# Low-rank adapter folded into eight full weights: one attention and mixture-of-experts layer on one core

## The chip, the cores and the metric

The kernel runs on one core of a Trainium2 chip. The metric is device time in microseconds of one execution. The time before is 573.34 us, the median of 3 runs (570.86 to 573.74).

## The reference

16 batches of 128 tokens with 256 features go through attention, whose input is first projected by a weight with a low-rank adapter chosen per batch, and then through a routed feed-forward layer.

```python
def cond(x, W, A, Bm, scalings, adapter_idx):        # x: [16, 128, 256], 8 adapters, rank 16
    H = einsum('btd,od->bto', x, W)
    xa = einsum('btd,brd->btr', x, A[adapter_idx])
    delta = einsum('btr,bor->bto', xa, Bm[adapter_idx])
    return H + delta * scalings[adapter_idx][:, None, None]

x = x + attn(cond(x, ...), Wq, bq, Wk, bk, Wv, bv, Wo, bo)      # causal, 16 heads of 16
x = x + ffn(cond2(x, itok_B_0_15, W2, b2), router, experts)     # cond2: one of 16 weights a batch;
                                                                # ffn: 16 experts, 4 for each token
```

## The kernel before

All data is float32. Each engine has its own program, and semaphores order them. Names of the form `x_ready` count results in PSUM, and `x_done` counts results copied out of it.

**Batches.** Step `i` of a loop that every engine runs (from -1 to 15) works on three batches: attention of batch `i` (`attn`), the projections of batch `i+1` (`proj`) and the tail of batch `i-1` (`tail`: normalising, output weight, routing). Steps 3 to 12 of the PE and SP programs are a hardware loop of two steps a turn, the others are written out.

The order of PE's work in a step is written by hand: scores of head groups 1 to 3, `p_xa` (the low-rank first product, 2 matmuls), `t_wo` (output weight), `transp(i,0)`, `p_h` (6 matmuls: 4 with the weight `WT`, 2 with the adapter's second factor `BT`), `t_x1T`, `pv(i,0)`, `p_qk` with the key weight (from here on K), `transp(i,1)`, `t_w2`, `p_qk` with the query weight (Q), `pv(i,1)`, and so on to `scores(i+1,0)`. `t_wo`, `p_h`, K, Q and the value product share one PSUM bank, `M[1]`, so each waits until the one before it was copied out: `p_h` waits for `x1_out` (VectorE adds the residual to what `t_wo` left there).

VectorE copies `xa` out with the adapter's scale (`xa_out`, between the row maximum of group 1 and the mask of group 2), masks the scores and takes row maxima, copies the attention outputs (`evac`), and does the routing. ScalarE does the exponentials and copies `hT`, `kT`, `qT` out of `M[1]`; `hT` comes after the first two exponentials of group 2. GpSimd expands the keys per head (`mask_k` into `kM`) and scatters the routed rows.

**Loads.** SP issues all direct loads on one hardware queue. `early(b)` loads `xT` and the adapter's two factors `AT` and `BT`, and waits until the product `h` two batches before is done; `expert(e)` loads one expert's weights (768 KB) and biases (384 KB) into `We` and `be`, one expert in each step 0 to 15; `late(b)` loads what the tail needs. Before the loop SP also issues a store of zeros over `more_rows` (2176 KB). In step 15 `load(0)` fetches the first 8 tiles of sorted rows.

**Tiles.** After the batches, 79 tiles of 128 routed rows go through `xt` (transpose), `gate_up`, the gated product and `down`, each with its expert's weights out of `We`. The first `gate_up` waits until all 16 experts are there.

Of the kernel before, what the change touches and what calls it, by code (L numbers as in the profile page):

```python
# [6 lines left out]
I32 = mybir.dt.int32  # L7
U32 = mybir.dt.uint32
ALU = mybir.AluOpType
# [3 lines left out]
B = 16  # L13
S = 128
H = 256
C = H // 128
# [4 lines left out]
CH = NH // C  # L21
RANK = 16
E = 16
D = 256
# [7 lines left out]
BE = 2 * D + H  # L32
TCOLS = E * RT
XW = H + 1 + E
RING = 8
# [12 lines left out]
def adaln_attn_moe(nc: bass.Bass, a, out):  # L48

    ctx = ExitStack()  # L50
    with ctx:
        def sb(name, shape, dt=F32):
            return ctx.enter_context(nc.sbuf_tensor(name, shape, dt))
# [4 lines left out]
        def sem(name):  # L58
            return ctx.enter_context(nc.semaphore(name))
# [7 lines left out]

        small = sb("small", [128, 128 + 2 * E + CH + 2 * C + C * E + 1 + B])
        at = [0]

        def part(width):
            at[0] += width
            return small[:, at[0] - width:at[0]]
# [8 lines left out]
        tile_id = part(1)  # L82
        token_of = part(B)
        patterns = sb("patterns", [128, (GH + 2) * 128], BF16)
        causal = patterns[:, 0:GH * 128]
# [19 lines left out]
        xa = sb("xa", [RANK, S])  # L105
        hT = sb("hT", [128, C, S])
# [48 lines left out]

        plan = BT[0][0:1, 0:2 * PLAN_COLS + E].bitcast(I32)
# [8 lines left out]
        def halves(t):  # L165
# [26 lines left out]
        s_rest = sem("other_constants_loaded")  # L192
        s_idx = sem("idx_loaded")
        s_early = [sem(f"early_loaded{i}") for i in range(2)]
        s_late = [sem(f"late_loaded{i}") for i in range(2)]
# [3 lines left out]
        s_tinit = sem("spare_tile_stored")  # L199
        names = ("xa_ready xa_done h_ready h_done q_ready q_done k_ready k_done v_ready v_done scores_ready "  # L200
                 "km_done mask_done max_done exp_done pt_ready pt_done pv_ready evac_done sum_done rinv_done rspread_done rinvT_ready oT_done "
# [78 lines left out]
        def _(sp):  # L280
            sp.dma_start(idx[:, :], a["idx"]).then_inc(s_idx, 16)

            def early(b, par, half):

                wait(sp, z["h_ready"], b - 1)
                sp.dma_start(xT[par][:], a["xT"][bass.ds(b, 1)].rearrange("o p c t -> (o p) c t")).then_inc(s_early[par], 16)
                if isinstance(b, int) and b == 0:

                    sp.dma_start(WT[:], a["WT"]).then_inc(s_first, 16)
                    sp.dma_start(small[:], a["small"]).then_inc(s_first, 16)  # L290
                    sp.wait_ge(s_idx, 16)
                ad = sp.value_load(idx[0:1, bass.ds(b, 1)], min_val=0, max_val=7)
                sp.dma_start(AT[par][:], a["AT"][bass.ds(ad, 1)].rearrange("o p c r -> (o p) c r")).then_inc(s_early[par], 16)
                sp.dma_start(BT[par][:], a["BT"][bass.ds(ad, 1)].rearrange("o r h -> (o r) h")).then_inc(s_early[par], 16)

# [41 lines left out]
            def pad_behind(lo, hi):  # L337
# [120 lines left out]
        def _(pe):  # L458
# [4 lines left out]

            def linger(i, first=0):

                if isinstance(i, int) and i == -1:
                    keep_busy(first, onesb, causal)

            def first_tiles(i):
# [15 lines left out]
            def t_x1T(b, par):  # L485
                wait(pe, z["x1_done"], b + 1)
                wait(pe, z["xa_done"], b + 1)
# [32 lines left out]

            def p_xa(b, par, half):
                wait(pe, s_early[par], (half + 1) * 48)
                wait(pe, z["lg_done"], b - 2)
                wait(pe, z["oT_done"], b - 1)
                for c in range(C):
                    m = pe.matmul(M[0][0:RANK, 0:S], AT[par][:, c, :], xT[par][:, c, :], start=(c == 0), stop=(c == C - 1))
                m.then_inc(z["xa_ready"], 1)

            def p_h(b, par):
                wait(pe, z["xa_done"], b + 1)  # L530
# [116 lines left out]
            def step(i, par, half):  # L647
# [3 lines left out]
                q, qh = 1 - par, (half + 1 if par else half)  # L651
                th = half if par else half - 1
                if attn:
                    scores(i, 1)
# [7 lines left out]
                if first_tiles(i):  # L662
# [6 lines left out]
                    m.then_inc(s_planrow, 1)  # L669
                if proj:  # L670
                    p_xa(i + 1, q, qh)
                    if isinstance(i, int) and i == -1:
                        keep_busy(3, zeros[:, 0:128], zeros)
                if isinstance(i, int) and i == 1:
# [3 lines left out]
                if attn:  # L678
                    transp(i, 0)
                if proj:  # L680
                    p_h(i + 1, q)
# [4 lines left out]
                if isinstance(i, int) and i == -1:  # L686
                    pe.wait_ge(s_wk, 32)
                linger(i, first=3)
                if proj:
                    wait(pe, z["h_done"], i + 2)  # L690
                    p_qk(i + 1, WkT, "k_ready")
                    linger(i, first=4)
                if attn:
# [5 lines left out]
                if proj:  # L699
                    wait(pe, z["k_done"], i + 2)  # L700
                    p_qk(i + 1, WqT, "q_ready")
                    linger(i, first=4)
                if attn:
# [203 lines left out]
        def _(dve):  # L907
# [66 lines left out]

            def xa_out(b, par, half):
                wait(dve, z["xa_ready"], b + 1)
                wait(dve, s_early[par], (half + 1) * 48)
                wait(dve, z["h_ready"], b)
                dve.tensor_scalar(out=xa[:], in0=M[0][0:RANK, 0:S], scalar1=BT[par][:, H:H + 1], scalar2=None, op0=ALU.mult)\
                    .then_inc(z["xa_done"], 1)  # L980

            def v_out(b, par):
# [174 lines left out]
            def step(i, par, half):  # L1157
# [12 lines left out]
                if first_tiles(i):  # L1170
# [4 lines left out]
                    assert n[0] == PLAN1  # L1175
                if proj:
                    xa_out(i + 1, q, qh)
                if attn:
# [209 lines left out]
```

## Time and profile before

| | |
|---|---|
| median of the runs | 573.34 us |
| profiled execution | 573.35 us, span 571.5 us |
| PE busy | 522.5 us (91%) |
| VectorE busy | 415.2 us (73%) |
| ScalarE busy | 253.7 us (44%) |
| GpSimd busy | 261.3 us (46%) |
| granted PE clock, mean | 0.969 of 2.4 GHz |

The time of an execution is its span (first to last instruction) and about 1.8 us around it. Times inside the program count from the span's start. An engine's busy share says how much it worked, not who waited for whom; that is read from the instructions in order of time. PE's matmuls overlap in the pipeline, so what one group costs is read from its start to the start of the next.

### The profile page before, as it was taken

To read this page: it belongs to the slowest core of one execution; us is meant where nothing else is said; L and a number is where in the kernel's file an instruction comes from. 1 tells how busy PE (TensorE), PEld (TensorE's weight loads), DVE (VectorE), ACT (ScalarE), POOL (GpSimd) and SP (SyncE) were. 2 spreads that over 40 slices of the span, in tenths; PEclk is the share of its full clock that TensorE was granted. 3 is DMA by queue.
4 is the path that set the end of the run, shared out by engine and by line. 5 is a ranking of instruction groups with operands and counts; after the bars stand their busy time and mean duration, and the time that the engine had idled before them with its cause. 6 is when DMAs were issued, how large, how long until landed. Compare 5 with 4: busy or idle time off the path is not lost. (4 is left out here: it accounts for less than half of the span.)

```text
span 571.5 us, 11594 instructions
## 1 busy us (share of the span) xinstructions
PE 522.5 (91%) x2774; PEld 339.7 (59%) x2776; DVE 415.2 (73%) x1139; ACT 253.7 (44%) x820; POOL 261.3 (46%) x196
## 2 busy tenths in 40 slices
PE   9999999999999999998988979799999999999900
PEld 4666666776666776665554546466666666666500
DVE  0668877777877777788776858678888888788812
ACT  2665565666565666554634313233333333333300
POOL 1411555444455544455326455354545555455520
PEclk9999999999999999999999989999999999999965
DMA  6914554344554444554405484745555555555469
GB/s 208 322 75 141 180 170 125 125 152 149 179 179 133 130 134 149 171 169 160 129 29 99 68 199 68 165 63 86 90 94 93 80 93 95 89 84 93 56 160 309
DMA packets 55166, 75.60 MB, mean 132 GB/s; under 512 B 8530, under 2 KB 45906, under 8 KB 54866
## 3 DMA queue, kind: packets, MB, share of 16 engines
q1 hardware_dynamic: 40690, 55.96, 32.9%
q0 software_dynamic: 14448, 19.31, 19.9%
q8 instruction: 12, 0.20, 0.1%
q14 instruction: 16, 0.13, 0.1%
HBM read 49.39 MB, written 28.23 MB: 136 GB/s over the span
## 5 line engine op out<-in xcount | busy, mean ns | idle before, releaser
L601 PE MATMUL bank<-We,xT 128*128 x316 | 149.8, 596 | 0.0
L410 POOL TENSOR_TENSOR kM<-kT,small 128x1024 f32<-128x1024 f32 x32 | 60.0, 1896 | 130.5 <-ACT kT L809 130.5
L796 ACT ACTIVATE P<-P,nmax 128x128 f32<-128x128 f32 x256 | 92.1, 393 | 47.4 <-DVE nmax L927 47.2
L643 PE MATMUL bank<-We,PT 128*128 x316 | 83.6, 388 | 3.0 <-ACT PT L833 2.6
L415 POOL DMA_INDIRECT x_sorted<-x,slot_row x64 | 63.9, 998 | 39.1 <-DVE x L1044 22.2
L601 PEld LDWEIGHTS bank<-We,xT 128*128 128x128 f32 x316 | 54.4, 192 | 37.9 <-issue 37.8
L823 ACT ACTIVATE xT<-bank 128x256 f32<-128x256 f32 x79 | 30.3, 383 | 93.1 <-PE bank L594 93.1
L559 PE MATMUL bank<-kM,qT 128*128 128x512 f32 x128 | 64.9, 612 | 0.0
L643 PEld LDWEIGHTS bank<-We,PT 128*128 128x128 f32 x316 | 54.7, 192 | 9.9 <-issue 5.6
L803 ACT ACTIVATE PT<-bank 128x512 f32<-128x512 f32 x64 | 37.9, 592 | 29.5 <-PE bank L566 28.7
L442 POOL DMA_INDIRECT out_rows<-WqT,kM x20 | 31.9, 1594 | 34.0 <-DVE WqT L1066 29.8
L442 POOL DMA_INDIRECT out_rows<-WoT,kM x20 | 31.9, 1597 | 32.7 <-DVE WoT L1066 27.6
L594 PEld LDWEIGHTS bank<-small,kM 128*128 128x128 f32 x140 | 19.4, 142 | 44.6 <-issue 31.9
L927 DVE TENSOR_REDUCE nmax<-P 128x4 f32<-128x512 f32 x64 | 43.8, 684 | 1.7
L442 POOL DMA_INDIRECT more_rows<-WqT,kM x20 | 31.5, 1574 | 27.5 <-DVE WqT L1066 24.2
L922 DVE TENSOR_TENSOR P<-bank,patterns 128x512 f32<-128x512 f32 x64 | 43.2, 676 | 0.4 <-PE bank L559 0.4
L1050 DVE TENSOR_TENSOR WT<-bank,be 128x512 f32<-128x512 f32 x40 | 27.6, 690 | 18.9 <-PE bank L601 16.8
L576 PE MATMUL bank<-PT,vpad 128*32 128x128 f32 x512 | 40.4, 279 | 0.2 <-ACT PT L803 0.2
L566 PE MATMUL bank<-small,P 128*128 128x128 f32 x256 | 39.5, 277 | 0.1
L594 PE MATMUL bank<-small,kM 128*128 128x128 f32 x140 | 27.2, 276 | 9.7 <-DMA kM<-x_sorted 9.7
L1050 DVE TENSOR_TENSOR WvT<-bank,be 128x512 f32<-128x512 f32 x39 | 26.9, 689 | 10.7 <-PE bank L601 10.6
L828 ACT ACTIVATE PT<-WT 128x256 f32<-128x256 f32 x40 | 16.7, 416 | 39.1 <-DVE WT L1055 39.1
(144 smaller groups left out, 903.9 us busy)
## 6 DMA issues: line engine op xcount, KB each, us to landing
We<-in_experts SPq DMA_DIRECT2D x16, 768.0 KB, 5.3
kM<-x_sorted SPq DMA_DIRECT2D x70, 136.5 KB, 2.6
be<-in_expert_biases SPq DMA_DIRECT2D x16, 384.0 KB, 6.4
W<-in_W SPq DMA_DIRECT2D x16, 256.0 KB
x_sorted<-in_pad_tile SPq DMA_DIRECT2D x17, 136.5 KB, 3.5
more_rows<-xb SPq DMA_DIRECT2D x1, 2176.0 KB, 9.1
xT<-in_xT SPq DMA_DIRECT2D x16, 128.0 KB
xrow<-in_x SPq DMA_DIRECT2D x16, 128.0 KB
```

The source lines that it names most:

```text
L410: pool.tensor_tensor(out=kM[:, c], in0=kT[:, c, :].unsqueeze(1).broadcast_to([128, CH, S]), in1=kmask[:].unsqueeze(2).broadcast_to([128, C ...
L415: pool.indirect_dma_start(out=x_sorted, out_offset=bass.IndirectOffsetOnAxis(ap=slot_row[bp][:, j:j + 1], axis=0), in_=x2[bp][:], in_offse ...
L442: pool.indirect_dma_start(out=(out, more_rows)[t % ACCS], out_offset=bass.IndirectOffsetOnAxis(ap=xg[t % RING][:, H:H + 1].bitcast(I32), a ...
L559: pe.matmul(SC[g][:], qT[:, c, :], kM[:, c, n:n + GH, :].rearrange("p e t -> p (e t)"), start=True, stop=True).then_inc(z["scores_ready"], 1)
L576: m = pe.matmul(PB[g % 2][at_row:at_row + 2 * HD, 0:S], v, PT[g % 2][:, n, :], start=(n % 2 == 0), stop=(n % 2 == 1))
L594: m = pe.transpose(XTB[par][:, c * 128:(c + 1) * 128], xg[slot][:, c * 128:(c + 1) * 128], ident[:])
L601: return pe.matmul(GU[par][:], xgT[par][:, c * 128:(c + 1) * 128], We[:, bass.ds(e * WE + c * 2 * D, 2 * D)], start=(c == 0), stop=(c == C ...
L643: m = pe.matmul(YB[par][:, 0:H], hhT[par][:, c * 128:(c + 1) * 128], We[:, bass.ds(e * WE + (C * 2 * D + c * H), H)], start=(c == 0), stop ...
L796: m = act.activation(P[:, g, n, :], P[:, g, n, :], ACT.Exp, bias=nmax[:, g, n:n + 1], accum_out=summed)
L922: dve.tensor_tensor(out=P[:, g], in0=SC[g][:].rearrange("q (h t) -> q h t", h=GH), in1=causal.rearrange("q (h t) -> q h t", h=GH), op=ALU. ...
L927: dve.tensor_reduce(out=nmax[:, g], in_=P[:, g], axis=AX.X, op=ALU.max, negate=True).then_inc(z["max_done"], 1)
L1050: dve.tensor_tensor(out=g2, in0=GU[par][:], in1=be[:, bass.ds(e * BE, 2 * D)], op=ALU.add)\
```

## The change

Before the loop, PE forms the product of the two factors for all 8 adapters, VectorE scales each and adds `WT`, and the eight full weights `Wa` (4096 elements of each partition) stand in the part of `We` that belongs to experts 13 to 15. From batch 1 on, `p_h` is 4 matmuls with a full weight `Wb`, which SP copies from `Wa` within SBUF (256 KB a batch); `p_xa`, `xa_out` and the loads of `AT` and `BT` are left for batch 0 alone. Both factors of all adapters are loaded in front of the key weight (384 KB). `Wb` has two buffers, one of them is `WT`. Experts 13 to 15 are loaded together in step 14, behind the last `p_h`. The bursts of matmuls that only kept PE busy in step -1 (`linger`) are gone.

```diff
+HELD = 3
-        AT = [sb(f"AT{i}", [128, C, RANK]) for i in range(2)]
-        BT = [sb(f"BT{i}", [RANK, H + 1]) for i in range(2)]
+        AT = sb("AT", [128, C, RANK])
+        Wb = [WT, sb("Wb1", [128, C, H])]
+        BT = sb("BT", [RANK, H + 1])
+        Wa = We[:, (E - HELD) * WE:(E - HELD) * WE + ADS * C * H]
+        xa = oT[0:RANK, 0, :]
+        lora_A = We[:, 0:H]
+        lora_B = We[:, H:3 * H].rearrange("p (j h) -> p j h", j=2)
...
+                    sp.dma_start(lora_A, a["lora_A"]).then_inc(s_adapters, 16)
+                    sp.dma_start(lora_B, a["lora_B"]).then_inc(s_adapters, 16)
+
+            def adapted(b, par):
+                ad = sp.value_load(idx[0:1, bass.ds(b, 1)], min_val=0, max_val=ADS - 1)
+                sp.dma_start(Wb[par][:].rearrange("p c h -> p (c h)"), Wa[:, bass.ds(ad * (C * H), C * H)]).then_inc(s_wb[par], 16)
...
+            sp.wait_ge(z["wa_done"], ADS)
+            adapted(1, 1)
+
             def step(i, par, half):
                 if within(i, 2):
                     early(i + 2, par, half + 1)
-                if within(i, 0, E):
+                    adapted(i + 2, par)
+                if within(i, 0, E - HELD):
                     expert(i)
...
+                if isinstance(i, int) and i == B - 2:
+                    sp.wait_ge(z["h_ready"], B)
+                    for e in range(E - HELD, E):
+                        expert(e)
...
+            def adapters(first):
+
+                pe.wait_ge(s_adapters, 32)
+                for n in range(4):
+                    wait(pe, z["wa_done"], first + n - 5)
+                for c in range(C):
+                    for n in range(4):
+                        rows = slice(n * PAIR, (n + 1) * PAIR)
+                        m = pe.matmul(bank[(first + n) % 6][:, c * H:(c + 1) * H], lora_A[rows, c * 128:(c + 1) * 128],
+                                      lora_B[rows, first // 4, :], start=True, stop=True)
+                        if c == C - 1:
+                            m.then_inc(z["wa_ready"], 1)
+
+            def p_h(b, par, half):
+                wait(pe, s_early[par], (half + 1) * 16)
+                wait(pe, s_wb[par], (half + par) * 16)
                 wait(pe, z["x1_done"], b - 1)
                 wait(pe, z["v_done"], b)
                 for k in range(C):
-                    dst = M[1][:, k * S:(k + 1) * S]
                     for c in range(C):
-                        pe.matmul(dst, WT[:, c, k * 128:(k + 1) * 128], xT[par][:, c, :], start=(c == 0), stop=False)
-                    m = pe.matmul(dst, BT[par][:, k * 128:(k + 1) * 128], xa[:], start=False, stop=True)
+                        m = pe.matmul(M[1][:, k * S:(k + 1) * S], Wb[par][:, c, k * 128:(k + 1) * 128],
+                                      xT[par][:, c, :], start=(c == 0), stop=(c == C - 1))
                 m.then_inc(z["h_ready"], 1)
...
+                if isinstance(b, int) and b == 0:
+                    pe.wait_ge(z["wa_done"], ADS)
                 pe.matmul(SC[g][:], qT[:, c, :], kM[:, c, n:n + GH, :].rearrange("p e t -> p (e t)"),
...
+                if first:
+                    first_h()
+                    adapters(0)
+                if proj and not first:
+                    p_h(i + 1, q, qh)
...
+            def adapted():
+
+                for n in range(ADS):
+                    a_n = n % 4 * 2 + n // 4
+                    dve.wait_ge(z["wa_ready"], n + 1)
+                    dve.scalar_tensor_tensor(out=Wa[:, a_n * C * H:(a_n + 1) * C * H], in0=bank[n % 6][:], scalar=scalings[:, a_n:a_n + 1],
+                                             in1=WT[:].rearrange("p c h -> p (c h)"), op0=ALU.mult, op1=ALU.add)\
+                        .then_inc(z["wa_done"], 1)
```

`adapters(4)` stands behind K of step -1. Two places show how the instructions move.

PE, from the last scores of batch 1 to the transpose of `x1` in step 1, before (L526 is `p_xa`, L482 `t_wo`, L566 `transp`, L536 and L537 `p_h`, L489 `t_x1T`):

```order
L559 MATMUL bank<-kM,qT 128x512 x2
L526 MATMUL bank<-xT,AT 16x128 x2
L482 MATMUL bank<-WoT,oT 128x256 x2
L566 MATMUL bank<-small,P 128x128 x4
L536 MATMUL bank<-xT,WT 128x128 x2
L537 MATMUL bank<-xa,BT 128x128
L536 MATMUL bank<-xT,WT 128x128 x2
L537 MATMUL bank<-xa,BT 128x128
L489 MATMUL bank<-small,x_0 128x128 x2
```

The same place in the changed kernel (L502 is `t_wo`, L608 `transp`, L576 `p_h`, L508 `t_x1T`):

```order
L601 MATMUL bank<-kM,qT 128x512 x2
L502 MATMUL bank<-WoT,oT 128x256 x2
L608 MATMUL bank<-small,P 128x128 x4
L576 MATMUL bank<-xT,WT 128x128 x4
L508 MATMUL bank<-small,x_0 128x128 x2
```

Four of PE's eight matmuls of `p_xa` and `p_h` are gone; `t_wo` follows the scores directly. `p_h` keeps its wait for `x1_out` and gets one for the copy.

SP, the changed kernel, from the end of the loads of step -1 into step 0 (TENSOR_LOAD reads the adapter's number for the copy, L311):

```order
L344 DMA more_rows<-xb 128x17x256
L310 TENSOR_LOAD idx
...
L311 DMA Wb<-We 128x512
L297 DMA xT<-in_xT 128x256
...
L311 DMA WT<-We 128x512
L327 DMA We<-in_experts 128x1536
```

The copy for batch 1 is issued behind the store of zeros over `more_rows`; before, batch 1's loads stood ahead of that store.

## Rows read from the trace of the kernel before

**Rows 1.** The page: busy time and share of the span.

```profile
PE 522.5 (91%) x2774; PEld 339.7 (59%) x2776; DVE 415.2 (73%) x1139; ACT 253.7 (44%) x820; POOL 261.3 (46%) x196
```

**Rows 2.** Instructions in order of time, PE, one step: start, duration, line, records.

```profile
150.73 0.61 PE L526 MATMUL bank<-xT,AT 128*16 128x128 f32 x4
151.27 1.13 PE L482 MATMUL bank<-WoT,oT 128*128 128x256 f32 x4
152.24 0.60 PE L566 MATMUL bank<-small,P 128*128 128x128 f32 x4
152.97 0.68 PE L536 MATMUL bank<-xT,WT 128*128 128x128 f32 x4
...
155.05 0.44 PE L489 MATMUL bank<-small,x 128*128 128x128 f32 x2
...
155.97 1.16 PE L543 MATMUL bank<-hT,WkT 128*128 128x128 f32 x8
156.97 0.60 PE L566 MATMUL bank<-small,P 128*128 128x128 f32 x4
...
159.26 0.63 PE L576 MATMUL bank<-PT,vpad 128*32 128x128 f32 x8
```

**Rows 3.** The same view, VectorE, from that step into the next.

```profile
150.87 0.69 DVE L927 TENSOR_REDUCE nmax<-P 128x4 f32<-128x512 f32 x1
151.47 0.33 DVE L979 TENSOR_SCALAR xa<-bank,BT 16x128 f32<-16x128 f32 x1
151.73 0.67 DVE L922 TENSOR_TENSOR P<-bank,patterns 128x512 f32<-128x512 f32 x1
152.44 0.42 DVE L966 TENSOR_TENSOR x<-bank,xb 128x256 f32<-128x256 f32 x1
...
159.94 0.29 DVE L953 COPY oT<-bank 64x128 f32<-64x128 f32 x1 [1.04 <-PE bank L576]
...
167.64 0.69 DVE L927 TENSOR_REDUCE nmax<-P 128x4 f32<-128x512 f32 x1
```

**Rows 4.** The same view, ScalarE, that step.

```profile
151.59 0.40 ACT L796 ACTIVATE P<-P,nmax 128x128 f32<-128x128 f32 x1 [0.95 <-DVE nmax L927]
...
153.62 0.68 ACT L796 ACTIVATE P<-P,nmax 128x128 f32<-128x128 f32 x2
155.15 0.38 ACT L787 ACTIVATE hT<-bank 128x256 f32<-128x256 f32 x1 [0.85 <-PE bank L537]
```

**Rows 5.** The same view, PE: `p_h` of batches 1, 2 and 15.

```profile
19.66 0.61 PE L536 MATMUL bank<-xT,WT 128*128 128x128 f32 x4
...
35.19 0.68 PE L536 MATMUL bank<-xT,WT 128*128 128x128 f32 x4
...
254.13 0.68 PE L536 MATMUL bank<-xT,WT 128*128 128x128 f32 x4 [0.28 <-issue]
```

**Rows 6.** VectorE later: the nearest operation to the scaled add.

```profile
297.00 0.48 DVE L1066 SCALAR_TENSOR_TENSOR WqT<-be,kM,bank 128x256 f32<-128x256 f32 x1 [0.46 <-PE bank L643]
```

**Rows 7.** The same view, ScalarE in step -1; then SP's issue of the zero store.

```profile
9.74 0.38 ACT L787 ACTIVATE hT<-bank 128x256 f32<-128x256 f32 x1 [4.77 <-PE bank L537]
...
12.67 0.43 SPq L327 DMA_DIRECT2D more_rows<-xb  x1
```

**Rows 8.** DMA issues: count, KB each, median us from issue to landing.

```profile
more_rows<-xb SPq DMA_DIRECT2D x1, 2176.0 KB, 9.1
```

**Rows 9.** Busy us by stretch, PE first; last PE clock, DMA share, GB/s.

```profile
267.00:268.00 1.00, 0.00 (x0) 0.00 (x0) 0.93 (x5) 0.00 (x0) 0.97 (x2) 1.00 1.03 409
...
270.00:271.00 1.00, 1.00 (x2) 0.10 (x1) 0.97 (x5) 1.00 (x5) 0.00 (x0) 0.50 0.77 301
...
262.00:278.00 16.00, 13.48 (x78) 7.61 (x76) 14.09 (x44) 8.38 (x30) 5.59 (x6) 0.89 0.63 192
```

**Rows 10.** The last expert's load (SP) and the first `gate_up` (PE), by time.

```profile
263.12 0.43 SPq L310 DMA_DIRECT2D We<-in_experts  x1
...
281.50 1.88 PE L601 MATMUL bank<-We,xT 128*128 x4
```

More of the change, by code:

```diff
@@ L22 @@
 RANK = 16
+ADS = 8
+PAIR = 2 * RANK
 E = 16
@@ L64, in adaln_attn_moe @@
         x_tiles = x_sorted.rearrange("(t p) w -> t p w", p=128)
-        small = sb("small", [128, 128 + 2 * E + CH + 2 * C + C * E + 1 + B])
+        small = sb("small", [128, 128 + 2 * E + CH + 2 * C + C * E + 1 + B + ADS])
         at = [0]
@@ L83, in adaln_attn_moe @@
         token_of = part(B)
+        scalings = part(ADS)
         patterns = sb("patterns", [128, (GH + 2) * 128], BF16)
@@ L193, in adaln_attn_moe @@
         s_idx = sem("idx_loaded")
+        s_lora = sem("first_adapter_loaded")
+        s_adapters = sem("all_adapters_loaded")
+        s_wb = [sem(f"adapted_weights_copied{i}") for i in range(2)]
         s_early = [sem(f"early_loaded{i}") for i in range(2)]
@@ L462, in keep_busy @@
                     pe.matmul(SC[0][:], left, right, start=True, stop=True)
-            def linger(i, first=0):
-                if isinstance(i, int) and i == -1:
-                    keep_busy(first, onesb, causal)
             def first_tiles(i):
@@ L519, in t_rank, with first_xa, first_h @@
                 pe.matmul(M[1][:, 0:E], onesb[:], selsum[:], start=False, stop=True).then_inc(z["rank_ready"], 1)
[L521 to L524, printed above, removed]
+            def first_xa():
+                pe.wait_ge(s_early[0], 16)
+                pe.wait_ge(s_lora, 32)
                 for c in range(C):
-                    m = pe.matmul(M[0][0:RANK, 0:S], AT[par][:, c, :], xT[par][:, c, :], start=(c == 0), stop=(c == C - 1))
+                    m = pe.matmul(M[0][0:RANK, 0:S], AT[:, c, :], xT[0][:, c, :], start=(c == 0), stop=(c == C - 1))
                 m.then_inc(z["xa_ready"], 1)
-            def p_h(b, par):
-                wait(pe, z["xa_done"], b + 1)
+            def first_h():
+                pe.wait_ge(z["xa_done"], 1)
+                for k in range(C):
+                    dst = M[1][:, k * S:(k + 1) * S]
+                    for c in range(C):
+                        pe.matmul(dst, WT[:, c, k * 128:(k + 1) * 128], xT[0][:, c, :], start=(c == 0), stop=False)
+                    m = pe.matmul(dst, BT[:, k * 128:(k + 1) * 128], xa, start=False, stop=True)
+                m.then_inc(z["h_ready"], 1)
+            def adapters(first):
+                pe.wait_ge(s_adapters, 32)
+                for n in range(4):
+                    wait(pe, z["wa_done"], first + n - 5)
+                for c in range(C):
+                    for n in range(4):
[7 more added lines that the diff above has]
+                wait(pe, s_wb[par], (half + par) * 16)
                 wait(pe, z["x1_done"], b - 1)
@@ L652, in step @@
                 th = half if par else half - 1
+                first = isinstance(i, int) and i == -1
                 if attn:
@@ L669, in step @@
                     m.then_inc(s_planrow, 1)
[L670 to L673, printed above, removed]
+                if first:
+                    first_xa()
+                    keep_busy(3, zeros[:, 0:128], zeros)
                 if isinstance(i, int) and i == 1:
@@ L679, in step @@
                     transp(i, 0)
-                if proj:
-                    p_h(i + 1, q)
+                if first:
+                    first_h()
+                    adapters(0)
+                if proj and not first:
+                    p_h(i + 1, q, qh)
                 if tail:
@@ L685, in step @@
                     pv(i, 0, par)
-                if isinstance(i, int) and i == -1:
+                if first:
                     pe.wait_ge(s_wk, 32)
-                linger(i, first=3)
                 if proj:
@@ L691, in step @@
                     p_qk(i + 1, WkT, "k_ready")
-                    linger(i, first=4)
+                if first:
+                    adapters(4)
                 if attn:
@@ L701, in step @@
                     p_qk(i + 1, WqT, "q_ready")
-                    linger(i, first=4)
                 if attn:
@@ L973, in x2_out, with first_xa_out @@
                 dve.tensor_tensor(out=x2[par][:, 0:H], in0=M[0][:, 0:H], in1=b2[par][:], op=ALU.add).then_inc(z["x2_done"], 1)
[L975 to L979, printed above, removed]
-                    .then_inc(z["xa_done"], 1)
+            def first_xa_out():
+                dve.wait_ge(z["xa_ready"], 1)
+                dve.wait_ge(s_lora, 32)
+                dve.tensor_scalar(out=xa, in0=M[0][0:RANK, 0:S], scalar1=BT[:, H:H + 1], scalar2=None, op0=ALU.mult)\
+                    .then_inc(z["xa_done"], 1)
+            def adapted():
[5 more added lines that the diff above has]
+                        .then_inc(z["wa_done"], 1)
             def v_out(b, par):
@@ L1175, in step @@
                     assert n[0] == PLAN1
-                if proj:
-                    xa_out(i + 1, q, qh)
+                if isinstance(i, int) and i == -1:
+                    first_xa_out()
+                    adapted()
                 if attn:
@@ L1373 @@
             p[:, None].astype(np.float32) - PLAN_AT,
-            p[:, None].astype(np.float32) + S * np.arange(B, dtype=np.float32)], -1),
+            p[:, None].astype(np.float32) + S * np.arange(B, dtype=np.float32),
+            np.tile(v["L0_cond_scalings"], (128, 1))], -1),
+        "lora_A": v["L0_cond_A"].reshape(ADS * RANK, H),
+        "lora_B": np.where(p[:, None, None] // RANK % 2 == np.arange(2)[:, None],
+                           v["L0_cond_Bm"].transpose(0, 2, 1).reshape(ADS * RANK, 1, H), np.float32(0)),
         "patterns": np.concatenate([np.tile(mask, (1, GH)), q < k, np.ones((128, 128))], -1).astype(bf),
```

12 lines of the change are left out of this document (5 added, 7 removed).

## The prediction

> **What bounds the kernel now.** The page comes first: PE is busy for 91% of the span and VectorE for 73% [rows 1]. Shares mix stages, so the next view is PE's instructions in order of time within one step [rows 2]. The reader is to see groups that start where the one before them leaves off, with one small hole: `transp` ends at 152.84 (152.24 + 0.60) and `p_h` starts at 152.97. VectorE's instructions of the same step show what `p_h` waited for: `x1_out` ends at 152.86 (152.44 + 0.42), 0.11 before [rows 3]. So a step is a round through several engines. VectorE's maximum of group 1 ends at 151.56, the mask of group 2 and `x1_out` follow until 152.86, PE runs from `p_h` at 152.97 to `pv(i,1)`, VectorE copies that out from 159.94 on, and works through to the next maximum of group 1, which ends at 168.33 [rows 2, 3]. That round takes 168.33 - 151.56 = 16.77 us. Over the 13 rounds from the `p_h` of batch 2 at 35.19 to that of batch 15 at 254.13 the mean is 16.84 [rows 5]. PE is nearly full, and VectorE beside it is in the chain.
>
> Behind the batches, 79 tiles follow in an order that the change leaves alone. Work saved in the batches is worth something if the first tiles can start earlier by as much.
>
> **The change, part by part.** The sum is made against the profiled execution, 573.35 us (span 571.5 and 1.85 around it), which is the median of the runs, 573.34.
>
> *`p_h` in a step.* It takes from 152.97 to 155.05, 2.08 us. Four matmuls of its shape without the adapter's are K: 155.97 to 156.97, 1.00 [rows 2]. So PE saves 1.08.
>
> *`p_xa`.* On PE it takes from 150.73 to 151.27, 0.54 [rows 2]. That lies ahead of `t_wo` and is not in the round through VectorE, whose mask stands before `x1_out` anyway. On VectorE `xa_out` costs from 151.47 to 151.73, 0.26 [rows 3], and that is in the round.
>
> *What ends last then.* Through VectorE the round would be 16.77 - 1.08 - 0.26 = 15.43. But K needs `hT`, and ScalarE makes it only after the exponentials of group 1, which start when the maximum is there (151.59), and two of group 2, which end at 154.30 (153.62 + 0.68). Before, ScalarE then waited 0.85 for `p_h` [rows 4]. Now it goes on: `hT` from 154.30 to 154.68, K at about 154.8 with 0.1 of signalling, instead of 155.97. So the round gets shorter by 1.17, not by 1.34, and is 15.60; ScalarE's exponentials are late next. PE alone would need 16.77 less 0.54, 1.08 and the hole of 0.13, that is 15.02. I take 15.60. There are 13 such rounds, and K of batch 15 in step 14 is the 14th: 14 x 1.17 = 16.4 saved.
>
> *The products for eight adapters.* 16 matmuls of 256 columns on 32 rows each. No row shows four of them side by side. `t_wo` has two of 256 columns in 0.97 (151.27 to 152.24) [rows 2], so a group of eight takes 3.9 one after the other, and 0.97 if four run at once. The eight scaled adds of 128x512 on VectorE: a sum of 256 columns with a scale takes 0.48 [rows 6], a plain one 0.42 with 256 and 0.67 with 512 [rows 3], so 0.73 each and 5.8 together (bounds 8 x 0.67 = 5.4 and 16 x 0.48 = 7.7). They start when `h` of batch 0 is done, at about 9.7 [rows 7], and the first products some 0.6 to 2.4 later. VectorE is done at about 16.3, or near 20 if the matmuls go one by one.
>
> *The first copy.* SP waits for these sums and then issues the copy of batch 1's weight, so at 16.5 to 20.5 with the reading of the adapter's number. Ahead of it in the queue stands the store of zeros: issued at 12.67, landed 9.1 later, at 21.8 [rows 7, 8]. The new loads are 384 KB and the dropped ones of batch 1 are 32 KB; at 409 GB/s [rows 9] the 352 KB put 0.9 on top, and the copy of 256 KB itself takes 0.6. `p_h` of batch 1 starts at about 23.5 instead of 19.66 [rows 5]: 3.8 lost. At the rate of the zero store, 2176 KB in 9.1 us, it would be 24.4. The queue thus hides the matmuls and sums above; without it they would set the start themselves, at 17 to 21. Step 0 then gives back 1.08 and 0.26 as above (ScalarE has long done its exponentials). Net 2.5 lost. The Trainium skill (DMA: Bandwidth & Descriptors, Queues, rings and completion order) says that on each DMA engine the descriptors of a queue are consumed in ring order. By that the copy stands behind the zeros, as taken here; if it could pass them it would land at 16.5 + 0.6, before `p_h` needs it, and the sum would be 3.8 lower. No row of before shows a small copy behind the store.
>
> *Copies later.* One is issued when `h` two batches before is done, so more than a round (15.6) ahead of its use, and takes 0.6 to 1.1. It is hidden, and it replaces two issues of SP by one. Without that cover it would cost up to 1.1 a round. `early` and `adapted` delay `expert` behind them in SP's order by one issue.
>
> *Experts 13 to 15.* 3 x 1152 KB, issued in step 14 where the last expert's load was issued before only in step 15: around 263.12, behind `late`. The first `gate_up` is at 281.50 [rows 10]. At 409 GB/s they take 8.5 us, at the mean rate around that time, 192 [rows 9], 18.0, until 281.1. Both are just hidden; the first tiles' loads behind them in the queue too. I put 0.
>
> *`linger`.* Its matmuls filled waits, so their end frees nothing.
>
> Sum: -16.4 + 2.5 = -13.9, so 573.35 - 13.9 = **559.5 us**.
>
> **Rivals.**
>
> *PE alone sets the round.* If ScalarE and VectorE get more slack than I read (other steps start their exponentials earlier), the round is 15.02, 0.58 less. 14 x 0.58 = 8.1: 551.4. For it speaks that PE is the fullest engine; against it that the hole before `p_h` is there already.
>
> *A costlier start.* PE waits about 2 us for the first copy and shorter for the sums. In the trace PE did nothing in 267 to 268, and at 270 to 271 the granted clock was 0.50, the 1.2 GHz level; the mean over 262 to 278 was 0.89, so 3.5 us were spent there, half of them lost: 1.8 [rows 9]. With this once or twice, the copy 1 us later and the late bound of the sums, the loss grows by 4 to 6: 564.5. The Trainium skill (TensorE: Matmul & The Clock Gate, HAM oscillation) says of kernels whose matmuls wait for transfers that the engine drops to the slower clock and starts its next group cold. The row of 270 agrees.
>
> *The step does not get shorter.* Then something that I do not see in the chain holds the round at 16.8, such as GpSimd's expansion of the keys; then the start's 3.8 stays and 0 comes back: 577.2, or 575 if half of it is made up. Against it: GpSimd is busy for 46% [rows 1].
>
> *The late experts, on the slow side.* The three loads share the DMA engines with the scatters and delay the first tiles. The first `gate_up` moves forward with the loads, so there are 18.4 us for them (263.12 to 281.50). To lose all 13.9 and 2.9 more, they would have to take 35.2 us, that is 98 GB/s or less, half the mean rate there. At 98 the time is 576.3.
>
> **How the numbers follow.** A measurement of this kernel tells about 0.5% (2.9 us) from no change. Chances: the forecast 0.60; PE alone 0.13; the costlier start 0.14; no shorter step 0.07, of which I give 0.05 to within 0.5%; late experts 0.06, of which 0.04 slower and 0.02 within. So faster 0.87, same 0.07, slower 0.06. The likeliest's own range is 556 to 563: rounds of 15.43 to 15.75, copy at 23.3 to 24.4. For 8 in 10 it reaches to PE alone, without its whole, and the costlier start: 552 to 566.5.
>
> **What would show it.** In the profile after: `p_h` of batch 1 at about 23.5 and waiting for the copy; 1.00 from `p_h` to `t_x1T`; the `p_h` of batches 2 and 15 about 203 us apart (13 x 15.6); ScalarE without a wait before `hT`, and K waiting for `hT`; VectorE's eight sums of about 0.73 each; the first `gate_up` some 14 us earlier, not waiting for experts. The prediction is wrong if the rounds stay near 16.8, if `p_h` waits for copies in later steps, or if PE stands still before the first tile.

## The result, and the profile after

The changed kernel takes 555.37 us, the median of 4 runs (553.15 to 556.06); the kernel before, timed beside it, 572.17 us (4 runs, 570.86 to 573.74). The ratio is 0.9699, with a 95% interval of 0.9657 to 0.974: faster by 3.0%. The profiled execution took 555.19 us with a span of 553.3, which is 18.2 less than the span before. Forecast were 559.5 and a range of 552 to 566.5.

The page, busy time and share of the span, answers to [rows 1].

```profile
PE 497.8 (90%) x2676; PEld 328.0 (59%) x2677; DVE 413.8 (75%) x1132; ACT 250.1 (45%) x820; POOL 260.4 (47%) x196
```

PE lost 24.7 us of work, more than the 18.2 by which the span shrank; no other engine changed much. PE's instructions in order of time, changed kernel, stand beside [rows 2, 5, 10] (L583 is K or Q, L590 the value product, L601 scores, L618 `pv`, L643 `gate_up`; the number in brackets is the idle time before; the profile has two records for each float32 matmul, so x8 are four).

```profile
11.84 1.15 PE L564 MATMUL bank<-We 32*128 32x256 f32 x16 [0.51 <-DVE We L1030]
14.22 1.16 PE L583 MATMUL bank<-hT,WqT 128*128 128x128 f32 x8 [1.24 <-DMA biases<-in_biases]
16.10 1.75 PE L590 MATMUL bank<-WvT,hT 128*128 128x256 f32 x4 [0.72 <-ACT qT L853]
17.64 4.72 PE L601 MATMUL bank<-kM,qT 128*128 128x512 f32 x8
...
23.80 1.13 PE L576 MATMUL bank<-xT,Wb 128*128 128x128 f32 x8 [0.41 <-issue]
...
37.97 1.13 PE L576 MATMUL bank<-xT,WT 128*128 128x128 f32 x8 [0.28 <-DVE x L1010]
...
127.99 1.03 PE L502 MATMUL bank<-WoT,oT 128*128 128x256 f32 x4
128.85 0.60 PE L608 MATMUL bank<-small,P 128*128 128x128 f32 x4
129.79 1.13 PE L576 MATMUL bank<-xT,WT 128*128 128x128 f32 x8 [0.34 <-issue]
130.76 0.38 PE L508 MATMUL bank<-small,x 128*128 128x128 f32 x2
131.07 0.63 PE L618 MATMUL bank<-PT,vpad 128*32 128x128 f32 x8
131.83 1.16 PE L583 MATMUL bank<-hT,WkT 128*128 128x128 f32 x8
...
145.25 1.13 PE L576 MATMUL bank<-xT,Wb 128*128 128x128 f32 x8 [0.53 <-DVE x L1010]
...
147.13 1.16 PE L583 MATMUL bank<-hT,WkT 128*128 128x128 f32 x8
...
237.46 1.13 PE L576 MATMUL bank<-xT,Wb 128*128 128x128 f32 x8 [0.88 <-DVE x L1010]
...
263.94 1.88 PE L643 MATMUL bank<-We,xT 128*128 x4
```

The `p_h` of batches 2 and 15 are 199.49 apart: 13 rounds of 15.345, where 16.842 stood before. The `p_h` of batch 2 comes 2.78 later than in [rows 5], that of batch 15 then 16.67 earlier, the first `gate_up` 17.56 earlier than in [rows 10]. So the 18.2 are: start +2.78, rounds -19.45, batch 15 up to the first `gate_up` -0.89, the tiles and the end -0.64.

VectorE in the same round and the next (beside [rows 3]); its first row is the eight scaled sums in step -1 (beside [rows 6]).

```profile
10.29 5.42 DVE L1030 SCALAR_TENSOR_TENSOR We<-bank,small,WT 128x512 f32<-128x512 f32 x8 [3.14 <-PE bank L564]
...
128.08 0.69 DVE L971 TENSOR_REDUCE nmax<-P 128x4 f32<-128x512 f32 x1
128.68 0.68 DVE L966 TENSOR_TENSOR P<-bank,patterns 128x512 f32<-128x512 f32 x1
129.28 0.41 DVE L1010 TENSOR_TENSOR x<-bank,xb 128x256 f32<-128x256 f32 x1
...
143.38 0.69 DVE L971 TENSOR_REDUCE nmax<-P 128x4 f32<-128x512 f32 x1
...
144.58 0.41 DVE L1010 TENSOR_TENSOR x<-bank,xb 128x256 f32<-128x256 f32 x1
```

ScalarE in both rounds (beside [rows 4]).

```profile
130.83 0.68 ACT L840 ACTIVATE P<-P,nmax 128x128 f32<-128x128 f32 x2
131.41 0.36 ACT L831 ACTIVATE hT<-bank 128x256 f32<-128x256 f32 x1
...
146.72 0.36 ACT L831 ACTIVATE hT<-bank 128x256 f32<-128x256 f32 x1
```

ScalarE no longer waits before `hT`, and K follows it: 0.06 behind its end in the first of these rounds (131.77 to 131.83), 0.05 in the next (147.08 to 147.13), and 0.05 or 0.06 for every batch from 3 to 14. `x1_out` now starts 0.60 after the mask of group 2 (129.28 - 128.68); in [rows 3] it was 0.71. Those 0.11 matter below.

SP's issues in the changed kernel (beside [rows 7, 10]).

```profile
12.46 0.43 SPq L344 DMA_DIRECT2D more_rows<-xb  x1
16.83 0.82 SPq L311 DMA_DIRECT2D Wb<-We  x1
...
244.23 0.43 SPq L327 DMA_DIRECT2D We<-in_experts  x1
...
246.86 0.63 SPq L329 DMA_DIRECT2D be<-in_expert_biases  x1
```

Its row of DMA issues for the zero store (beside [rows 8]).

```profile
more_rows<-xb SPq DMA_DIRECT2D x1, 2176.0 KB, 10.6
```

The same view of the first copy alone, in the changed kernel, then in e1 below, where the store of zeros comes after it:

```profile
Wb<-We SPq DMA_DIRECT2D x1, 256.0 KB, 6.9
Wb<-We SPq DMA_DIRECT2D x1, 256.0 KB, 2.4
```

In the changed kernel the zero store landed at 23.06, the copy at 23.73 (16.83 + 6.9), and `p_h` of batch 1 began at 23.80. Busy time by stretch, changed kernel (beside [rows 9]; PE first, then PEld, VectorE, ScalarE, GpSimd; clock, DMA share, GB/s last).

```profile
16.00:18.00 2.00, 1.90 (x5) 1.59 (x6) 0.05 (x1) 0.04 (x1) 2.00 (x2) 0.62 1.08 385
18.00:20.00 2.00, 2.00 (x3) 0.67 (x2) 0.79 (x2) 0.00 (x0) 0.06 (x1) 0.53 1.09 387
20.00:22.00 2.00, 2.00 (x6) 0.76 (x4) 1.93 (x4) 0.96 (x5) 0.00 (x0) 1.00 1.03 365
...
290.00:292.00 2.00, 1.40 (x9) 1.25 (x10) 0.16 (x1) 1.77 (x4) 1.58 (x2) 1.00 0.60 66
292.00:294.00 2.00, 2.00 (x10) 0.98 (x8) 1.66 (x5) 0.38 (x1) 0.73 (x2) 1.00 0.84 140
```

PE waited 1.24 for the biases, and from 16 to 20 us the granted clock was near its lower level of 1.2 GHz: the four score matmuls took 4.72 us. The two rows from 290 us on are for a comparison below.

### The profile page after: what moved, and what is told of

Same layout as the page of the kernel before. It is cut to its first block and busy times, and to the rows that moved or that the text cites. A ratio compares the mean times of both kernels' runs of the same rounds, so it can differ in the third digit from the quotient of the medians.

```text
span 553.3 us, 11299 instructions
## 1 busy us (share of the span) xinstructions
PE 497.8 (90%) x2676; PEld 328.0 (59%) x2677; DVE 413.8 (75%) x1132; ACT 250.1 (45%) x820; POOL 260.4 (47%) x196
## 3 DMA queue, kind: packets, MB, share of 16 engines
q1 hardware_dynamic: 40498, 59.80, 35.1%
## 5 line engine op out<-in xcount | busy, mean ns | idle before, releaser
L643 PE MATMUL bank<-We,xT 128*128 x316 | 150.6, 599 | 0.0
L643 PEld LDWEIGHTS bank<-We,xT 128*128 128x128 f32 x316 | 54.7, 193 | 38.1 <-issue 38.0
L601 PE MATMUL bank<-kM,qT 128*128 128x512 f32 x128 | 66.0, 621 | 0.2 <-issue 0.2
L467 POOL DMA_INDIRECT out_rows<-WoT,kM x20 | 31.9, 1597 | 32.9 <-DVE WoT L1118 28.2
L467 POOL DMA_INDIRECT more_rows<-WqT,kM x20 | 31.4, 1572 | 27.6 <-DVE WqT L1118 24.3
L618 PE MATMUL bank<-PT,vpad 128*32 128x128 f32 x512 | 40.4, 279 | 0.2 <-ACT PT L847 0.2
L608 PE MATMUL bank<-small,P 128*128 128x128 f32 x256 | 39.5, 277 | 0.4 <-ACT P L840 0.4
```

The source lines that it names most:

```text
L467: pool.indirect_dma_start(out=(out, more_rows)[t % ACCS], out_offset=bass.IndirectOffsetOnAxis(ap=xg[t % RING][:, H:H + 1].bitcast(I32), a ...
L618: m = pe.matmul(PB[g % 2][at_row:at_row + 2 * HD, 0:S], v, PT[g % 2][:, n, :], start=(n % 2 == 0), stop=(n % 2 == 1))
L643: return pe.matmul(GU[par][:], xgT[par][:, c * 128:(c + 1) * 128], We[:, bass.ds(e * WE + c * 2 * D, 2 * D)], start=(c == 0), stop=(c == C ...
```

## Experiments

All are timed against the kernel before, run beside them. Since the runs of one kernel lie some 3 to 5 us apart, small effects are read from the `p_h` of batches 1, 2 and 15 and the first `gate_up` of the profiled execution.

### The start: queue or clock

Four kernels move or fill what stands in step -1.

```diff
 e1_zeros_later (SP); the small store of zeros ahead of it, over `out`, moves too
-            sp.dma_start(more_rows..., zrow...)
             sp.wait_ge(z["wa_done"], ADS)
             adapted(1, 1)
+            sp.dma_start(more_rows..., zrow...)
 e2_keep_warm (PE), behind adapters(4) and behind Q of batch 0
+                    keep_busy(5, onesb, causal, M[0])
+                    keep_busy(4, onesb, causal, M[0])
 e3_both: both.   e4_biases_first: both, and the load of the biases moved ahead of the factors
```

> The store of zeros is issued behind the first copy instead of ahead of it. By the prediction's step (the queue alone sets the start) the copy lands near 18 and p_h of batch 1 starts at 20 to 21 instead of 23.8, so some 3 us come off: 552. By the rival (the sums, the late biases and the slower clock bring the other inputs of p_h only at 23.4, so the copy was late by the 0.4 that PE waited) p_h starts at 23.3 to 23.5 and the time is 555, no change.

> Nine matmuls whose result nobody reads are put back into PE's two waits of step -1 (behind the second half of the adapters' products and behind Q). If the waits there cost the clock, the granted clock stays at 1.00 from 16 to 20, the value product and the scores get short again (3.6 us for the first four scores instead of 4.7), and PE gets to p_h 1 to 2 us earlier; but the copy still lands at 23.7, so p_h of batch 1 stays at 23.7 and the time at 555 if the copy is the second limit.

> Both edits. If two limits stand side by side (copy at 23.7, the rest at 23.4), only this run moves p_h of batch 1: to 21.5 to 22, some 2 us off, 553. If the queue alone set the start, it gives what the zeros later gave alone, and no more.

> Both edits, and the biases (264 KB to all partitions) are loaded ahead of the two adapter factors. Q and the expansion of the keys waited for them until 14.2. If their lateness is the next limit, Q starts about 1 us earlier and p_h of batch 1 at 20.5 to 21; if the 384 KB of factors only move behind them and hold up the products instead, no gain over both edits.

| | median us (ratio, 95%) | `p_h` of 1 | of 2 | first `gate_up` |
|---|---|---|---|---|
| changed kernel | 555.37 (0.9699) | 23.80 | 37.97 | 263.94 |
| e1_zeros_later | 554.71 (0.9678, 0.9637 to 0.9719) | 20.50 | 35.25 | 261.09 |
| e2_keep_warm | 558.21 (0.9738, 0.9684 to 0.9792) | 23.32 | 38.73 | 265.03 |
| e3_both | 554.91 (0.9701, 0.9655 to 0.9746) | 21.17 | 35.91 | 261.29 |
| e4_biases_first | 556.61 (0.9725, 0.9682 to 0.9768) | 21.87 | 36.61 | 263.10 |

With the zeros behind the copy (e1), `p_h` of batch 1 comes 3.30 earlier, and it does not wait. Of the 3.30 only the 0.41 before `p_h` was a wait for the copy; PE itself came earlier as well, because the biases landed 5.4 us after their issue in that execution and 6.9 in the changed kernel's. The unread matmuls alone (e2) show the copy by itself: PE is ready at 21.54 and waits 1.78.

PE of e2_keep_warm:

```profile
16.68 3.60 PE L601 MATMUL bank<-kM,qT 128*128 128x512 f32 x8
...
23.32 1.14 PE L576 MATMUL bank<-xT,Wb 128*128 128x128 f32 x8 [1.78 <-issue]
...
25.39 2.08 PE L583 MATMUL bank<-hT,WkT 128*128 128x128 f32 x8
```

In the five kernels with the store of zeros ahead of it (the changed kernel, its repeat, e2, e5, e6) the copy landed 5.7 to 6.9 us after its issue, and `p_h` began 0.7 us after the store's landing each time. In the five with the copy ahead (e1, e3, e4, e10, e12) it landed in 2.4 to 3.0 and `p_h` did not wait. So the queue can hold `p_h`.

None of the four totals is told apart from the changed kernel's. e1 missed the 552 and e3 the 553 that were expected, and e2 lies 3 us above the 555: its first `gate_up` is only 1.09 later, the rest went in the first tiles (below). e4 brings nothing: with the biases moved ahead, the factors and so the products come later (`p_h` of batch 1 at 21.87, 0.70 behind e3). Yet one execution each misled on the rest: in e1 PE did not wait for the biases at all, and I took it that the zeros had delayed them too. The changed kernel once more, and e1 with a ScalarE edit (e10; both below), refute that. PE of the repeated changed kernel:

```profile
12.82 1.16 PE L583 MATMUL bank<-hT,WqT 128*128 128x128 f32 x8
...
15.66 3.63 PE L601 MATMUL bank<-kM,qT 128*128 128x512 f32 x8
...
23.86 1.13 PE L576 MATMUL bank<-xT,Wb 128*128 128x128 f32 x8 [3.30 <-issue]
...
25.85 2.08 PE L583 MATMUL bank<-hT,WkT 128*128 128x128 f32 x8
```

PE of e10_zeros_hT, with the zeros behind the copy:

```profile
13.93 1.16 PE L583 MATMUL bank<-hT,WqT 128*128 128x128 f32 x8 [1.05 <-DMA biases<-in_biases]
...
17.35 4.71 PE L601 MATMUL bank<-kM,qT 128*128 128x512 f32 x8
...
22.94 0.72 PE L576 MATMUL bank<-xT,Wb 128*128 128x128 f32 x5
```

The biases land early or late, whatever the zeros do: 6.9, 6.5, 6.1, 5.9 and 5.5 us after their issue with the zeros ahead of the copy, 6.6, 5.8, 5.7 and 5.4 with the zeros behind it. Why they vary is not shown. That makes two limits of nearly one size. Where the biases came latest without a cover (6.6 in e10, 6.9 in the changed kernel), PE waited over 1 us for them, the clock behind that wait fell to about half, the scores took 4.7, and PE gets to `p_h` at 22.9 to 23.4 by itself. In e2 they came at 6.5, but the unread matmuls stood in the wait: the clock stayed at 1.00 and the scores took 3.60. Early biases (the repeat) bring PE to `p_h` at 20.6, where it waits 3.30 for the copy behind the zeros; then the clock falls after that wait, K takes 2.08 instead of 1.16, and batch 2's `p_h` comes at 39.32, 0.5 beyond what I expected of the repeat at most. K took 2.08 after the waits of 1.78 in e2 and 2.17 in e5 too, but 1.16 after the wait of 1.78 in e6. The copy costs 0.4 us in the one execution and 3.3 in the other.

### The round: which 0.54 mattered

```diff
 e6_xa_on_pe: the changed kernel (PE), ahead of t_wo
+                    for c in range(C):
+                        pe.matmul(M[0][0:RANK, 0:S], AT[:, c, :], xT[q][:, c, :], start=(c == 0), stop=(c == C - 1))
 e5_hT_first: the changed kernel (ScalarE); exps(i, 2, last=GH // 2) moved behind the copy of hT
 e8_no_adapter: the kernel before without p_xa, xa_out and the matmuls with BT
```

> The changed kernel with the two matmuls of the low-rank product p_xa put back on TensorE ahead of t_wo in each step of batches 2 to 15; nobody reads what they compute, and VectorE has no copy of it. Prediction's step (PE ahead of t_wo is not in the round): rounds stay 15.35 +- 0.05, first gate_up 263.9 +- 0.7, total 555 +- 1.5. Rival (t_wo comes later, and with it x1_out on VectorE, which then no longer follows right on the mask): rounds 15.45-15.6, first gate_up at 265.4-267.4, total 557-559.

> The changed kernel, but ScalarE copies hT before the first two exponentials of score group 2. Theory A (in half of the rounds K waits for hT, so ScalarE's order is inside the round there): the mean round from batch 2's p_h to batch 15's falls from 15.35 us to 15.15-15.25, the first gate_up matmul comes at 261.3-262.6 us (263.94 in the changed kernel), the total at 552.5-554. Rival B (the other half waits for x1_out on VectorE, and the two paths take turns as the later one): rounds 15.30-15.40, first gate_up within 0.7 us of 263.9, total 555 +- 1.5. Rival C (the exponentials that now come 0.36 us later hold back the transposes and the next group): rounds 15.5 or more, total 557 or more.

> The kernel before, with the low-rank product left out altogether (p_xa, xa_out and the third matmul of each quarter of p_h; so the adapter's part is missing from h; its factors are still loaded). Theory (what the steps gain is all that the adapter cost there, and the copies in SBUF cost the steps nothing): rounds 15.35 +- 0.06 as in the changed kernel, batch 2's p_h at 33.5-34.0 us (35.19 before), first gate_up at 260-261.5 us, total 551-553.5. Rival (the copies of 2 KB rows and their waits take from the steps as well): rounds 15.25 us or less, first gate_up under 259.5, total under 551.

| | median us (ratio, 95%) | `p_h` of 2 | mean round | first `gate_up` |
|---|---|---|---|---|
| before | 572.17 | 35.19 | 16.842 | 281.50 |
| changed kernel | 555.37 (0.9699) | 37.97 | 15.345 | 263.94 |
| e6_xa_on_pe | 562.48 (0.983, 0.9796 to 0.9864) | 37.41 | 15.755 | 268.14 |
| e5_hT_first | 555.16 (0.9708, 0.9665 to 0.9751) | 38.73 | 15.242 | 262.47 |
| e8_no_adapter | 553.91 (0.9667, 0.9634 to 0.9699) | 33.91 | 15.363 | 259.7 |

Two matmuls that nobody reads (the edit has them for batch 1 as well) add 0.41 to the mean round, more than the rival expected, and the total lies above the rival's range as well. VectorE in e6:

```profile
145.86 0.68 DVE L972 TENSOR_TENSOR P<-bank,patterns 128x512 f32<-128x512 f32 x1
146.94 0.42 DVE L1016 TENSOR_TENSOR x<-bank,xb 128x256 f32<-128x256 f32 x1 [0.39 <-PE bank L502]
```

PE in e6:

```profile
145.23 0.61 PE L721 MATMUL bank<-xT,AT 128*16 128x128 f32 x4
145.77 1.13 PE L502 MATMUL bank<-WoT,oT 128*128 128x256 f32 x4
146.74 0.60 PE L608 MATMUL bank<-small,P 128*128 128x128 f32 x4
147.61 1.13 PE L576 MATMUL bank<-xT,Wb 128*128 128x128 f32 x8 [0.28 <-DVE x L1016]
```

`x1_out` would be free to start 0.60 after the mask, as in the changed kernel, but waits 0.39 for `t_wo`: it starts 0.20 after PE goes on to `transp`. In [rows 2, 3] it is the same 0.20 (152.24 to 152.44). So the round of before went through `t_wo` on PE, with `p_xa` ahead of it, and `xa_out` on VectorE lay beside that: e6 has no `xa_out` at all, and its round is 16.842 - 15.755 = 1.087 shorter, which is `p_h` alone (2.08 before, 0.97 after).

No run has `xa_out` without `p_xa`. By [rows 3] `x1_out` waited only 0.11 in that round (0.71 less 0.60), so with `xa_out` kept, `p_xa` would have been worth about 0.11 there, an estimate; the 0.41 needs both gone.

e5 shows what of ScalarE's order is left. There K starts 1.84 after `p_h` (130.02 to 131.86), in the changed kernel's round above 2.04 (129.79 to 131.83), and the mean round falls by 0.10 as expected. So `hT` holds the round of the changed kernel, and the next limit lies 0.10 below it. Its total, 555.16, missed the expected 552.5 to 554 and is not told apart from the changed kernel's; its start was one with a wait for the copy (2.17 at `p_h` of batch 1).

e8 has the changed kernel's rounds, within 0.02, without any copies: the copies cost the steps nothing. Behind `hT` one thing lies hidden, though. In e8 `p_h` starts 0.10 or 0.11 after the end of `x1_out` in every round. In the changed kernel that is so only in the first step of each turn of the loop (129.69 to 129.79); in all other steps it is 0.25 or 0.26 (144.99 to 145.25). K waits for `hT` anyway, so its rounds do not show it; with `hT` early (e5) the rounds from K to K take turns of 15.11 and 15.25. `p_h` of the changed kernel has one wait more, the one for the copy; that this is the cause is not shown.

Batch 2's `p_h` shows what the change pays at the start: 33.91 in e8 against 37.97. e8's first `gate_up` was 4.2 earlier than the changed kernel's, its profiled execution only 1.0 shorter, and its median missed the expected 553.5 by 0.4.

### The late experts

```diff
 e9_held_in_before: the kernel before (SP)
-                if within(i, 0, E):
+                if within(i, 0, E - 3):
                     expert(i)
+                if isinstance(i, int) and i == B - 2:
+                    sp.wait_ge(z["h_ready"], B)
+                    for e in range(E - 3, E):
+                        expert(e)
```

> The kernel before, with only one part of the change: the last three experts' weights are loaded together in step 14, once h has been read for the last time, rather than one in each step. Theory (they land long before gate_up needs them): first gate_up 281.5 +- 0.7 us, total 573 +- 2. Rival (the late loads are late or crowd out the weights of step 15): first gate_up 283.5 us or later, or weights' waits of over 1 us in step 15 that were not there before, total 575.5 or more.

It took 573.13 us, a ratio of 1.0002 (0.9978 to 1.0027). SP's last load of the experts, and the first `gate_up` on PE:

```profile
265.45 0.65 SPq L312 DMA_DIRECT2D be<-in_expert_biases  x1
```

```profile
281.33 1.88 PE L605 MATMUL bank<-We,xT 128*128 x4
```

281.33 against 281.50: moving the loads costs nothing.

### The improved form, and how far the same kernel varies

```diff
 e10_zeros_hT: e1_zeros_later + e5_hT_first.   e11_after_again: the changed kernel
 e12_all_three: e3_both + e5_hT_first
```

> The changed kernel with both edits that helped by themselves: the zero store issued behind the first copy, and hT copied ahead of the first two exponentials of score group 2. Theory (the two places are one behind the other, so their gains add): batch 2's p_h at 35.1-35.6 us, rounds 15.24 +- 0.03, first gate_up at 259.0-260.0 us (263.94 in the changed kernel), total 3.5-5 us under the changed kernel timed beside it, at 550.5-552.5. Rival (what is gained ahead of the tiles is given back behind the first gate_up, as 1 to 2 us of it were when the zeros alone were moved): first gate_up as above, total within 2 us of the changed kernel's.

> The changed kernel as it is, on the same chip as its improved form, to measure how far its own start and its total vary. Theory (the zero store decides the start by way of the biases or of the first copy, whichever is later): batch 2's p_h between 37.0 and 38.8 us with a low clock somewhere in 14 to 28 us, rounds 15.33-15.36, first gate_up 263-265 us, total 553-557. Rival (the 37.97 us of the one profile was a chance of that execution): batch 2's p_h under 36.5 us, with the clock at 1.00 throughout 10 to 40 us.

> The changed kernel with three edits: the zero store behind the first copy, nine unread matmuls that keep TensorE busy ahead of and behind Q of batch 0, and hT copied ahead of the first two exponentials of score group 2. Theory (the unread matmuls bridge the wait for the biases, so the good start no longer depends on when they land): batch 2's p_h at 35.7-36.8 us with the clock at 1.00 in 16 to 20 us, rounds 15.24 +- 0.03, first gate_up at 259.5-261 us, total 551-553.5, the lowest of the series. Rival (the biases' landing is worth as much as the unread matmuls cost, and the tiles' time varies by more than both): batch 2's p_h in the same range as the improved form without them (37.40 there), total 552.5-554.5, not told apart from it.

| 6 runs each | median us (range) | ratio, 95% | `p_h` of 2 | mean round | first `gate_up` |
|---|---|---|---|---|---|
| e11_after_again | 555.84 (552.76 to 557.17) | 0.9691, 0.9657 to 0.9726 | 39.32 | 15.344 | 264.67 |
| e10_zeros_hT | 552.93 (551.26 to 555.72) | 0.9652, 0.9620 to 0.9683 | 37.40 | 15.243 | 262.07 |
| e12_all_three | 551.39 (550.79 to 554.79) | 0.9641, 0.9603 to 0.9679 | 35.74 | 15.249 | 260.41 |

e10's start missed its 35.1 to 35.6, because the biases came late in that execution; its first `gate_up` and its total missed their ranges too, the total by 0.4. In e12 it was 35.74, the clock 1.00 from 14 to 24 us, and e12 has the lowest median of all, 4.0 under the changed kernel's first. That does not show the bridge at work: the biases landed 5.8 us after their issue in that execution, and e5's at 6.1 kept the clock at 1.00 there without one. What shows it is e2 beside e10 (6.5 and 6.6; scores in 3.60 and 4.71). e12's interval still touches those of e10 and of the repeated changed kernel. That the three edits act where they should is shown by the positions in the table; the size of their gain in the total, 1 to 5 us, is not settled.

Where part of such gains goes is in the first tiles. From the first to the ninth `gate_up` pass 31.2 us in the changed kernel's profile, 31.4 before and 31.3 in e12, but 33.0 in e1, 33.9 in e2, 33.4 in e8 and 32.9 in e10 and the repeated changed kernel. Busy time by stretch, repeated changed kernel:

```profile
290.00:292.00 2.00, 0.47 (x2) 0.47 (x3) 0.97 (x3) 1.79 (x4) 1.70 (x2) 0.82 0.50 84
292.00:294.00 2.00, 2.00 (x8) 1.53 (x7) 0.00 (x0) 0.69 (x2) 1.09 (x1) 0.50 0.93 141
294.00:296.00 2.00, 2.00 (x6) 1.00 (x5) 1.65 (x5) 0.38 (x1) 0.62 (x1) 0.83 0.61 126
```

PE waits for the first sorted rows in every execution: 2.83 us before, 2.54 in the changed kernel's first profile, 2.74 here. Here the clock then falls to 0.50, as it does in e1 (2.71) and e8 (2.76); before, in the first profile (the last two rows of its stretches, above) and in e12 (2.66) it stays at 1.00. Between the two executions of the changed kernel that is worth 1.7 us, and it comes and goes.

## Why the prediction held, point by point

*The direction held, and so did the path that was said to end last.* The rounds got shorter, the start longer, and nothing took it back at the tiles. The sum of -13.9 was 4.3 too small, and nearly all of that is one term.

*The rounds: right on what ends last, wrong in size.* Forecast 1.17 for each of 14, 16.4; measured 1.497 for each of 13 and 0.89 for the last stretch, 20.3. That K would wait for `hT` held for every batch from 3 to 14. The term that was mis-sized is the path from the end of the maximum to K: I counted 3.24, and it is 3.06 (128.77 to 131.83), since `hT` starts 0.10 before the exponentials ahead of it end and K 0.06 behind `hT`, not 0.12. Two smaller parts add to these 0.18. From K to the end of the next maximum I left the 12.36 of [rows 2, 3]; it is 12.24 (131.83 to 144.07), and a small sum of VectorE on that way, `selsum`, takes 0.29 instead of 0.49, for a reason that is not shown. And the round of 16.77 that I took lies 0.07 under the mean.

*A second step failed without reaching the sum:* that `p_xa` "lies ahead of `t_wo` and is not in the round", while `xa_out`'s 0.26 "is in the round". e6 shows the reverse: with `xa_out` gone, PE's `p_xa` is worth 0.41 a round, and taking `xa_out` off beside it is worth nothing. It entered only the 15.43 that the prediction set aside for ScalarE's path. A trace of it stood in [rows 3]: `xa_out` and the mask each start before the operation ahead of them has ended, by 0.09 and 0.07; `x1_out` starts 0.04 after the mask's end, because it waited for `t_wo`.

*`p_h`.* Forecast 1.00 for four matmuls, measured 0.97 (129.79 to 130.76).

*The products and the sums.* Eight sums in 5.42, forecast 5.8, done at 15.71. Eight of the products go in 1.15 (11.84), at the side of the bounds, 0.97 and 3.9, where four run at once.

*The first copy.* Forecast 23.5, measured 23.80 and 23.86. The copy did not pass the zeros: issued at 16.83, it landed at 23.73, behind their landing at 23.06; in e1, ahead of them, it took 2.4. By the Trainium skill (DMA: Bandwidth & Descriptors, Queues, rings and completion order) each DMA engine consumes a ring's descriptors in order; the trace agrees, 6.9 from issue to landing against 2.4. What the prediction left out is that PE would come to `p_h` late by itself when the biases land late.

*The net loss of the start.* Forecast 2.5, measured 2.78, and 4.13 in the repeat, where step 0 gave back 0.07 instead of 1.36. That the first came so close is partly luck: its biases were late, so that PE waited only 0.41 for the copy and the clock did not fall after it. The rival of a costlier start was thus partly there: K of step 0 took 2.08 after a wait of 3.30. The Trainium skill (TensorE: Matmul & The Clock Gate, HAM oscillation) tells of groups that start at the slower clock after a wait for a transfer; the rows of the repeat, e2 and e5 agree, those of e6 do not (K in 1.16 after a wait of 1.78).

*Copies later, experts 13 to 15, `linger`.* No `p_h` waited for a copy from batch 2 on, and e8 and e9 put copies and late experts at nothing, as forecast. That the end of `linger` frees nothing holds, but something has to fill PE's wait when the biases are late: without it the scores took 4.7, with e2's unread matmuls 3.60.

*The other rivals.* "PE alone sets the round" came nearest of them in its number, 551.4, but its round of 15.02 was not reached: holes of 0.28 to 0.88 us before `p_h` remain. "No shorter step" and "late experts" did not happen.

## What to carry to other kernels

When two engines feed one instruction (here `t_wo` on PE and the mask on VectorE feed `x1_out`), a hole of 0.1 us in front of it tells which of the two is in the round; work taken off the other is worth nothing, and work taken off this one is worth what it takes up to the next limit, which was the mask, 0.11 away, as long as `xa_out` stood. A small transfer that the first step needs should be issued ahead of a bulk store that nobody waits for soon: it took a wait of up to 3.3 us off PE here, though no total shows that clear of the scatter. A start that hangs on a transfer's landing should be looked at in two or three executions before it is explained.

## What the runs showed of the hardware

- One and the same load of 264 KB landed 5.4 to 6.9 us after its issue. Landing 1.4 later (6.9 against 5.5) brought PE to `p_h` 2.8 later (23.39 against 20.56): the clock fell behind the wait, and the same four score matmuls took 4.72 instead of 3.63.
- A copy of 256 KB within SBUF landed 2.4 to 3.0 us after its issue with no bulk store ahead of it on its queue, and 5.7 to 6.9 behind the store of 2176 KB.
- After waits of one length the granted clock fell in some executions and not in others: after 1.78 us in e2 but not in e6, after 2.71 to 2.76 in e1, e8 and the repeat but not after 2.83 before.
- Eight matmuls with 32 rows and 256 columns, in four row groups, took 1.15 us, where two full ones of that width take 0.97 [rows 2]. That is a factor of 3.4 over one after the other.
- In the rounds of the changed kernel two lengths alternate from `p_h` to `p_h`, 15.15 and 15.46, but from K to K they are all 15.30 to 15.32 between batches 4 and 14, since K follows `hT`. What alternates is how long behind `x1_out` `p_h` starts, 0.10 or 0.25. With `hT` copied earlier (e5) the lengths are 15.10 and 15.26 either way.
